# Reordered feed-forward steps around a selective scan, with fewer filler products

## What was changed

`fac2` of jobs 0 to 2 stands ahead of a drive on GpSimd (in unit 6 of the next sequence; for job 2 in unit 2), where it stood behind it. In jobs 0 and 1 `xn2` and `tr2` come one unit sooner, TensorE's `g` one unit later, and `xd` one unit sooner. In the last sequence the steps of job 2 from `xn2` to `hs` mostly move one unit ahead. The zero products in units 10, 11 and 50 go, and two at the end (`hot 2`, four products in the profile). `x1b` of job 2 moves behind the scans; for that job 2 keeps `x1` in a buffer of its own, the free `xin[:, 1]`.

```diff
 EARLY "PE":
-           10: [("hot", 8)], 11: [("hot", 8)], 12: [("bias", 0)], 13: [("z0", 1), ("z1", 1)],
+           12: [("bias", 0)], 13: [("z0", 1), ("z1", 1)],
 PROJ:
-    "PE": {0: ["u0a"], 1: ["u0b"], 2: ["u1a", "u1b"], 5: ["xd"], 6: ["z0", "z1"], 8: ["dt0", "dt1"]},
+    "PE": {0: ["u0a"], 1: ["u0b"], 2: ["u1a", "u1b"], 4: ["xd"], 6: ["z0", "z1"], 8: ["dt0", "dt1"]},
 FFN:
-    "PE": {3: ["wo"], 8: ["tr2"], 10: ["s0", "s1"], 11: ["g0", "g1"], 13: ["eu0", "eu1"], ...
-    "ACT": {5: ["wo"], 7: ["xn2"], 8: ["tr2"], 10: ["s"], 12: ["g"], 14: ["eu"], 17: ["fo"]},
+    "PE": {3: ["wo"], 7: ["tr2"], 10: ["s0", "s1"], 12: ["g0", "g1"], 13: ["eu0", "eu1"], ...
+    "ACT": {5: ["wo"], 6: ["xn2"], 7: ["tr2"], 10: ["s"], 12: ["g"], 14: ["eu"], 17: ["fo"]},
-    "POOL": {6: ["fac2"], 8: ["x1b"], 14: ["hs"]},
+    "POOL": {8: ["x1b"], 14: ["hs"]},
 TAIL:
-    "PE": {1: [("wo", 2)], 2: [("hot", 8), ("bt", 1)], 4: [("tr2", 2)], 5: [("s0", 2), ("s1", 2)], 6: [("g0", 2), ("g1", 2)],
-           8: [("eu0", 2), ("eu1", 2)], 9: [("wo", 3)], 10: [("fo0", 2)], 11: [("fo1", 2), ("fo2", 2)], 12: [("tr2", 3)],
+    "PE": {1: [("wo", 2)], 2: [("bt", 1)], 3: [("tr2", 2)], 4: [("s0", 2), ("s1", 2)], 6: [("g0", 2), ("g1", 2)],
+           7: [("eu0", 2), ("eu1", 2)], 9: [("wo", 3), ("fo0", 2)], 10: [("fo1", 2), ("fo2", 2)], 12: [("tr2", 3)],
-    "ACT": {2: [("wo", 2)], 3: [("xn2", 2)], 4: [("tr2", 2)], 5: [("s", 2)], 7: [("g", 2)], 8: [("eu", 2)], 10: [("wo", 3)], 11: [("xn2", 3)],
-            12: [("fo", 2), ("tr2", 3)], ...
+    "ACT": {2: [("wo", 2), ("xn2", 2)], 3: [("tr2", 2)], 4: [("s", 2)], 6: [("g", 2)], 7: [("eu", 2)], 10: [("wo", 3)], 11: [("fo", 2), ("xn2", 3)],
+            12: [("tr2", 3)], ...
-    "POOL": {2: [("fac2", 2)], 7: [("x1b", 2)], 8: [("hs", 2)], 10: [("fac2", 3)]},
+    "POOL": {7: [("hs", 2)], 10: [("fac2", 3)]},
 LAST:
-    "PE": [("acc", 3), ("wo", 4), ("fo0", 3), ("fo1", 3), ("fo2", 3), ("bt", 2), ("hot", 2), ("tr2", 4), ("hot", 4), ...
+    "PE": [("acc", 3), ("wo", 4), ("fo0", 3), ("fo1", 3), ("fo2", 3), ("bt", 2), ("tr2", 4), ("hot", 4), ...
-    "POOL": [("fac2", 4), ("x1b", 3), ("x1b", 4)],
+    "POOL": [("x1b", 2), ("fac2", 4), ("x1b", 3), ("x1b", 4)],
...
+AHEAD_OF_DRIVE = {N * (j + 1) + (6 if j < LATE - 1 else 2): [("fac2", j)] for j in range(LATE)}
 order:
         yield ("unit", u)
+        if engine == "POOL":
+            yield from AHEAD_OF_DRIVE.get(u, [])
+            yield ("drive", u)
...
+        x1_of, x1b_of = ([xin[:, 1] if j == LATE - 1 else v[:, :, :] for j in range(JOBS)] for v in (x1, x1b))
 GpSimd, x1b:
-                    if 1 <= j <= LATE:
-                        pool.wait_ge(res_ok, j)
-                    if j == JOBS - 1:
+                    if j in (1, LATE):
+                        pool.wait_ge(res_ok, 1 if j == 1 else LATE - 1)
+                    if j in (LATE - 1, JOBS - 1):
                         pool.wait_ge(xn2_ok, chunks_to(j))
 ScalarE, wo:
-                    if 1 <= b <= LATE:
-                        act.wait_ge(x1b_ok, b)
+                    if b in (1, LATE):
+                        act.wait_ge(x1b_ok, 1 if b == 1 else LATE - 1)
                         act.wait_ge(xn2_ok, chunks_to(b - 1))
```

More of the change, by code:

```diff
@@ L516, in _ @@
                         c_multiply(g - 1)
-                    if g + LEAD < UNITS:
-                        unit(g + LEAD)
+                elif s == "drive":
+                    if b + LEAD < UNITS:
+                        unit(b + LEAD)
                 elif s == "fac1":
@@ L549, in _ @@
                     pool.wait_ge(x1_ok, j + 1)
-                    if 1 <= j <= LATE:
-                        pool.wait_ge(res_ok, j)
-                    if j == JOBS - 1:
+                    if j in (1, LATE):
+                        pool.wait_ge(res_ok, 1 if j == 1 else LATE - 1)
+                    if j in (LATE - 1, JOBS - 1):
                         pool.wait_ge(xn2_ok, chunks_to(j))
-                    tt(out=x1b[:, cs, :], in0=x1[:, cs, :], in1=bias_tok[:, :].unsqueeze(1).broadcast_to([128, len(chunks(j)), D]),
+                    tt(out=x1b_of[j][:, cs, :], in0=x1_of[j][:, cs, :], in1=bias_tok[:, :].unsqueeze(1).broadcast_to([128, len(chunks(j)), D]),
                        op=ALU.add).then_inc(x1b_ok, 1)
@@ L762, in _ @@
                     for c in chunks(j):
-                        fn(xn2[:, c, :], x1[:, c, :], ACT.Identity, scale=inv2[:, b, c:c + 1],
+                        fn(xn2[:, c, :], x1_of[j][:, c, :], ACT.Identity, scale=inv2[:, b, c:c + 1],
                            bias=shift2[:, b, c:c + 1]).then_inc(xn2_ok, 1)
@@ L768, in _ @@
                     act.wait_ge(stat2_ok, chunks_to(b))
-                    if 1 <= b <= LATE:
-                        act.wait_ge(x1b_ok, b)
+                    if b in (1, LATE):
+                        act.wait_ge(x1b_ok, 1 if b == 1 else LATE - 1)
                         act.wait_ge(xn2_ok, chunks_to(b - 1))
-                    fn(x1[:, cs, :].rearrange("p c d -> p (c d)"), m[:, tokens_of(b)], ACT.Identity).then_inc(x1_ok, 1)
+                    fn(x1_of[b][:, cs, :].rearrange("p c d -> p (c d)"), m[:, tokens_of(b)], ACT.Identity).then_inc(x1_ok, 1)
                     if b < JOBS - 1:
@@ L1233, in _ @@
                     v.scalar_tensor_tensor(out=res[:, b % 2, cs].rearrange("p c d -> p (c d)"), in0=m[:, at], scalar=0.5,
-                                           in1=x1b[:, cs, :].rearrange("p c d -> p (c d)"),
+                                           in1=x1b_of[j][:, cs, :].rearrange("p c d -> p (c d)"),
                                            op0=ALU.mult, op1=ALU.add).then_inc(res_ok, 1)
```

## The program it belongs to

```python
x = x + mamba(layernorm(x), ...)          # twice normalised: the block has its own layernorm too
x = x + ffn(layernorm(x), ...)

# mamba, for 256 inner channels and 16 states
u2 = silu(conv4(u) + conv_b);  dt = softplus(dt_lo @ W_dt + b_dt);  A = -exp(A_log)
h  = exp(dt * A) * h + (dt * u2) * B       # decay, drive: a scan along the tokens
y  = sum_n h * C + u2 * D;   y = y * silu(z);   return x + res_scale * (y @ W_out)

# ffn
shared = (silu(x @ sw1 + sb1) * (x @ sw3 + sb3)) @ sw2 + sb2
routed = (sum over 2 of 8 experts of gelu(x @ w1[e] + b1[e]) @ w2[e] + b2[e]) / 2
return (shared + routed) / 2
```

## Where the time went without the edit

| | us |
|---|---|
| time, median of 3 | 268.66 (267.91 to 268.95) |
| the profiled execution, its own time / its span | 267.87 / 266.1 |
| busy: TensorE, VectorE, GpSimd, ScalarE | 243.5, 236.0, 224.3, 206.3 |
| VectorE busy in 120 to 140 and 140 to 160 us | 19.83 and 19.83 of 20 |
| VectorE busy in 160 to 170 us | 8.43 of 10 |
| GpSimd busy in 197 to 211, 211 to 228, 228 to 244 us | 13.77 of 14, 16.69 of 17, 15.28 of 16 |
| share of the chain that ended last: PE, ACT, POOL, DVE | 36%, 17%, 17%, 13% |

### Profiler output for the unedited kernel

How to read it: one execution, slowest core, us unless ns; L and a number is a source line. 1 busy time by engine, 2 the same in 40 slices (tenths; PEclk the granted TensorE clock), 3 DMA queues, 4 the chain that set the end, 5 groups by cost and what they waited for, 6 DMA issues and landing times.

```text
span 266.1 us, 3227 instructions
## 1 busy us (share of the span) xinstructions
PE 243.5 (92%) x912; PEld 144.4 (54%) x912; DVE 236.0 (89%) x313; ACT 206.3 (78%) x353; POOL 224.3 (84%) x151
## 2 busy tenths in 40 slices
PE   5896999899999999679999999969999689988994
PEld 4682443347343454234544545425588368777993
DVE  3888899999999999989999997899999998999330
ACT  2359679999696959999897679999995799879152
POOL 5372999999999989999999996999979999996120
PEclk9999999999999999999999999999999999999999
DMA  6656998067986000479680004597931000000011
GB/s 142 171 137 216 354 387 316 12 206 205 354 249 250 1 0 10 168 253 346 195 305 0 0 10 155 164 284 273 313 119 34 5 1 2 0 0 2 2 39 39
DMA packets 25376, 38.06 MB, mean 143 GB/s; under 512 B 1727, under 2 KB 8692, under 8 KB 25358
## 3 DMA queue, kind: packets, MB, share of 16 engines
q1 hardware_dynamic: 25104, 37.72, 43.9%
q0 software_dynamic: 96, 0.07, 0.2%
q10 hardware_dynamic: 158, 0.07, 0.1%
HBM read 36.54 MB, written 1.31 MB: 142 GB/s over the span
## 4 chain that ended last, share of the span: by engine, by line
PE 36%; ACT 17%; POOL 17%; DVE 13%; issue 9%; DMA 6%; SPq 0%; ACTq 0%; POOLq 0%; DVEq 0%
PE yacc L867 15%; POOL drive L480 10%; DVE decay L1117 7%; ACT decay L597 6%; PE bank L921 5%; DMA bcbc<-bc_scratch 4%; POOL hcp L505 3%; ACT L636 2%; ACT L582 2%; PE bank L948 2%; DVE h_sb L1117 2%; PE bank L991 2%; DMA xin<-in_L_attn_x_dram 2%; ACT gz L617 1%; PE bank L1040 1%
## 5 line engine op out<-in xcount | busy, mean ns | idle before, releaser
L480 POOL TENSOR_TENSOR drive<-wdt,bcbc 128x1024 f32<-128x1024 f32 x63 | 147.5, 2364 | 8.2 <-DMA bcbc<-bc_scratch 4.6
L867 PE MATMUL yacc<-hc,ident 128*128 128x512 f32 (+1 forms) x240 | 90.7, 511 | 1.7 <-DVE yg L1086 1.7
L1117 DVE TENSOR_TENSOR_SCAN decay<-decay,drive 128x512 f32<-128x512 f32 x74 | 86.6, 1214 | 1.9 <-ACT decay L597 0.9
L597 ACT ACTIVATE decay<-dt,a_neg 128x512 f32<-128x512 f32 x96 | 61.8, 679 | 12.1 <-DVE hc L1146 7.5
L867 PEld LDWEIGHTS yacc<-hc,ident 128*128 128x128 f32 x240 | 44.3, 190 | 37.5 <-issue 29.7
L1146 DVE TENSOR_TENSOR hc<-decay,bcbc 128x1024 f32<-128x1024 f32 x37 | 45.3, 1224 | 1.1
L505 POOL TENSOR_TENSOR hcp<-h_sb,bcbc 128x1024 f32<-128x1024 f32 x16 | 37.8, 2361 | 2.2 <-DVE h_sb L1117 1.6
L602 ACT ACTIVATE decay<-dt,a_neg 128x256 f32<-128x256 f32 x64 | 26.6, 462 | 8.0 <-DVE hc L1146 5.8
L1117 DVE TENSOR_TENSOR_SCAN h_sb<-decay,drive 128x512 f32<-128x512 f32 x26 | 30.3, 1206 | 0.9 <-POOL drive L480 0.9
L867 PE MATMUL yacc<-hcp,ident 128*128 128x512 f32 (+1 forms) x80 | 30.2, 509 | 0.3 <-POOL hcp L505 0.3
L582 ACT ACT_TABLE_LOAD x18 | 23.1, 1283 | 1.3
(11 more groups left out here) (163 smaller groups left out, 335.7 us busy)
## 6 DMA issues: line engine op xcount, KB each, us to landing
bcbc<-bc_scratch SPq DMA_DIRECT2D x64, 512.0 KB, 6.7
xin<-in_L_attn_x_dram SPq DMA_DIRECT2D x8, 128.0 KB, 3.9
w_e<-in_L_ffn_w_dram SPq DMA_DIRECT2D x2, 512.0 KB
out_dram<-res SPq DMA_DIRECT2D x6, 128.0 KB, 2.4
w_s<-in_L_ffn_sw_dram SPq DMA_DIRECT2D x3, 128.0 KB
w_in<-in_L_attn_W_in_dram SPq DMA_DIRECT2D x1, 256.0 KB, 4.5
bc_scratch<-small SPq DMA_DIRECT2D x4, 64.0 KB, 1.6
out_dram<-res SPq DMA_DIRECT2D x3, 64.0 KB, 2.1
```

What stands on the lines that cost most here:

```text
L480: ins = nc.gpsimd.tensor_tensor(out=by_state(drive[:, g % DRIVES], states), in0=wdt[:, b % 2, hf, t0:t0 + size].unsqueeze(1).broadcast_to( ...
L597: fn(kept(r), dt[:, b % 2, hf, :], ACT.Exp, scale=a_neg[:, hf, n:n + 1]).then_inc(decay_ok, 1)
L867: ins = mm(y, ident[:, :], by_state(product(g), states)[:, i], start=(first and i == 0), stop=(last and i == states - 1))
L1117: v.tensor_tensor_scan(hs_row[k], kept(r), drive[:, g % DRIVES, k], 0.0, ALU.mult, ALU.add).then_inc(scan_ok, 1)
```

## A guess before measuring

VectorE was taken to bound the kernel up to about 187 us, GpSimd from 197 to 244 us, with TensorE's fixed chain behind. Gains 1.2 + 1.0 + 0.4 = 2.6 us: 268.66 to about 266.0 us, range 264.0 to 267.9.

## On the chip

Slower: a run takes 1.3% more time than it did.

The changed kernel takes 272.28 us (median of 4, 271.76 to 272.96) against 268.81 us for the kernel before beside it: ratio 1.0134, 95% interval 1.0099 to 1.0170. It is slower, by some 3.5 us. The profiled execution took 272.41 us, with a span of 270.5 us (before 266.1). The profile of the kernel before is of one of its faster runs (267.87 us; its medians here lie between 268.66 and 269.54), so a difference between it and another profile can be too large by 1 us or more, and the ratios count where whole times are compared.

A forecast was written before the change was run, and what follows sets the result against it.

The forecast's parts named there:

- both holes fill with work that is there: Mid-kernel, TensorE's waits before job 0's transpose (2.14 us) and gate products (1.68 us) fill; 1.2 us of VectorE's wait gained.
- case for slower: Jobs 0 and 1: ScalarE's 1.6 us normalising before a silu pair delays decay rows, VectorE twice; 270.6 us, slower 0.09.
- VectorE has enough room behind it to give most of that back: Last sequence: VectorE makes good most of a scan's 1.6 us wait, leaving 1.0 us gained.
- the moved bias addition: Last sequence: job 2's bias addition (1.27 us) behind GpSimd's last product brings that product forward by as much.
- The late scan: Last sequence: decay rows move behind job 2's earlier gelu, so the scan at 224.27 waits some 1.6 us.
- The zero products at the end: After GpSimd's last product: removing four zero products (0.45 us) ahead of the transpose in TensorE's chain gives 0.4 us.
- The ones in units 10 and 11: Zero products removed elsewhere than at the end: claimed to lie off the path, with no gain counted.

## Review

### Why the prediction was wrong

The prediction was 266.0 us, 2.6 us faster, from three terms: TensorE's holes ahead of two steps of job 0 are filled (1.2 us), a bias addition leaves GpSimd's full stretch (1.0 us), and zero products leave the end (0.4 us). Measured were 272.28 us, a ratio of 1.0134 to the kernel before.

**The main cause is a move that the prediction gave no price at all.** TensorE's `xd`, the projection to dt, B and C, stands one unit sooner, in unit 4 instead of 5. In the first sequence this puts it ahead of the transpose `tr1` of sequence 2 (counted from 0), and ScalarE, which empties both, still takes the transpose first. All projection steps go through two PSUM banks in TensorE's order. So `xd` sits finished in its bank from about 45 to 49.35 us, TensorE waits 2.61 us for that bank before its next step (the `z` products, for the gate of the Mamba block), and VectorE, which had no slack, loses 3.6 us between 40 and 60 us (busy 16.30 of 20 us where it was 19.89). Putting `xd` back alone brought the kernel to 269.07 us (ratio 0.9993); moving `xd` alone in the kernel before cost a ratio of 1.0139, the whole of it. Keeping `xd` early and letting ScalarE copy it before the transpose gave 269.15 us (0.9998): the place of `xd` does no harm when both engines have the same order.

**Part of that loss is TensorE's clock.** After the wait of 2.61 us the `z` products took 3.65 us; four of that shape take 1.98 us at the upper level of 2.4 GHz. The mean granted clock of 40 to 60 us was 0.91, so part of it ran at 1.2 GHz. With the wait filled by zero products the same products took 1.99 us, the clock was 1.00, and the kernel took 270.42 us, a ratio of 1.0034 (1.0008 to 1.0059). By the ratios the clock makes some 70% of the loss, by the start of VectorE's step behind the stretch, in the profiles, a third (1.3 of 3.8 us); the rest is the wait itself. The Trainium skill, "TensorE: Matmul & The Clock Gate", section "A second HAM failure mode: psum-queue depth-cycling", tells of a bf16 kernel whose TensorE, as it cycles through its banks, pauses briefly and often between groups of products, so that the clock swings between its two levels, and the slow work comes on top of the pauses. Here it is f32 and a single pause; the trace agrees in that the work behind it was slow: 3.65 us where 1.98 are the rule.

**The step "both holes fill with work that is there" was right and worth nothing.** The wait before job 0's transpose fell from 2.14 to 0.27 us, that before the gate products from 1.68 to none. But TensorE then met VectorE's pace and waited 1.72 us for a product (121.78 us), and between 140 and 160 us it is busy 20.00 of 20 us in both kernels. VectorE's wait for the accumulator near 164 us, the 1.29 us of which the prediction wanted 1.2, is made in that late stretch and not by the holes some 45 and 55 us sooner. It even grew: with `xd` put back it was 2.34 us, because normalising (1.63 us on ScalarE) now stands ahead of the silu of `z`, which frees a bank, and the transpose ahead of an accumulation. With these two steps at their old units it was 1.30 us, with the first hole open as before (2.15 us) and the second filled, so neither sets it. So in the traces -1.2 us was +1.05. The prediction had named this kind of delay in its case for slower, but at 3.2 us over two jobs and as a delay of the decay rows.

**The step "VectorE has enough room behind it to give most of that back" failed.** Job 2's gelu, a unit sooner, was to delay one scan by 1.6 us, and VectorE was to make most of it good, so that 1.0 us of the 1.27 us of the moved bias addition was left. The bias addition was sized rightly: between its first and last product of the last sequence GpSimd gains 1.25 us (with `xd` put back 241.13 - 198.39 = 42.74 us, before 241.47 - 197.48 = 43.99 us). The late scan was foreseen too: its decay row comes behind the gelu, and VectorE waited 1.82 us (forecast 1.6). But it won little back: the scan that waited started 2.82 us later than before (227.09 against 224.27 us, 0.9 of it brought along from the start of the sequence), and its last scan for a product on GpSimd, with hardly a gap between, still 2.06 us later (238.63 against 236.57). That scan gates ScalarE's last rows, these stand ahead of the silu of job 3, and that ahead of a matmul which TensorE's order puts before the last accumulation; so the accumulation began 2.15 us behind the end of GpSimd's last product (245.63 against 243.48 us), where before it began at once (243.88 against 243.82). With job 2's steps at their old units that lag was 0.76 us (244.58 against 243.82) and the time 267.97 us, ratio 0.9957 (0.9932 to 0.9982). So the rest of the change is a gain when job 2 stays at its old units, with the bias addition behind the scans; by the traces the earlier job 2 took that back.

**The zero products at the end were sized rightly.** Behind the last accumulation the chain shortened by 0.47 us (266.1 - 249.33 = 16.77 to 270.5 - 254.20 = 16.30), forecast 0.4. The ones in units 10 and 11 lay off the path, as said: without them TensorE was busy 16.67 instead of 19.97 us in 60 to 80 us, and VectorE 19.54 against 19.65. Those of unit 50, and the powers moved ahead of a drive, were not tried alone.

In sum, without `xd` the rest of the change cancels out: ratio 0.9993 (0.9963 to 1.0024), where a gain of 1% was forecast.

### What to carry to other kernels

When steps of several engines share a small ring of buffers, moving a step on the engine that fills is only half a move: compare, buffer by buffer, the order in which one engine fills with the order in which the other empties, in every stage that the table entry touches, the first one too. Price every moved line of a diff, above all one that looks harmless on an engine with slack. And a hole is worth only what the next wait on the busy engine loses by it: look for the wait that ends last there, and see in which stretch it is made.

### What the runs showed of the hardware that was not expected

Behind a pause of TensorE of 2.61 us work ran at the lower clock, in the changed kernel and in the kernel before with `xd` moved alone (clock 0.91 in 40 to 60 us in both), and that made between a third and 70% of the loss. The kernel before showed a clock of 1.00 in 20 to 40 us in its profile, but the changed one and the one with `xd` put back, with the same program up to there, showed 0.91 in that stretch, and it did no harm with `xd` put back: VectorE's 17.83 us there against 18.03 before, and full behind it. Across 25 runs of the unchanged kernel in one series the mean clock lay between 0.977 and 0.997 and the time between 267.7 and 272.0 us, so that differences of a few tenths of a per cent need many runs here.
